# Reordering the small work around a quantised feed-forward layer and a low-rank projection

### What is the reference?

```python
x = x + tanh(g_xattn[0]) * L0_xattn(ln(x), ctx, ctx)        # 32 query heads of 8, 8 key heads
x = x + tanh(g_ffn[0])   * L0_ffn(ln(x), w_gate_up, w_down)
x = x + tanh(g_xattn[1]) * L1_xattn(ln(x), ctx, ...)        # 16 heads, rope on 192 wide queries
x = x + tanh(g_ffn[1])   * L1_ffn(ln(x), 4-bit weights, block scales, LoRA, biases)

def L0_ffn(x, w_gate_up, w_down):       # I = 704
    # q(v): rows of v rounded to 127 steps of their largest magnitude, times that step
    gate, up = split(q(x) @ q(w_gate_up).T)
    return q(silu(gate) * up) @ q(w_down).T

def L1_xattn(h, kv, ...):
    q_big = rope((h @ Wq.T per head) @ w_kc_q)
    scores = (q_big @ W_qr) @ (rope(kv) @ W_kr).T
    return (softmax(scores) @ rope(kv) @ w_kc_kv per head) @ Wo.T

def L1_ffn(x, ...):                     # weights (q - 7.5) * scale of a block of 64
    y = relu(x @ w_up + b_up + x @ a_up @ b_up_lora)
    return y @ w_down + b_down + y @ a_down @ b_down_lora
```

### Which lines change?

- GpSimd casts the selector (`sel`) after VectorE has finished the queries' parts.
- VectorE takes the maxima of w2's two halves in two places: the first after those of w1, the second after `xqm`.
- The split of w1's scales moves from VectorE to GpSimd. w2's scales are no longer split; f32 products with the identity spread them over the partitions, after the first keys.
- ScalarE's Silu table load stands ahead of the first copy of w1; the Exp table load moves from before `fold_T` to after `projected1(1)`.
- The two casts of `lu_b` on ScalarE and the first step on VectorE stand earlier; `up_scales` and `dequant_up` come ahead of the ropes.
- TensorE's order of `fold_out`, `fold_T`, `queries1`, `big` and w2's transposes is changed.
- `xh4` is computed and transposed in two halves.

```diff
 # GpSimd
+            pool.wait_ge(sq_ready, SH)
             gp.tensor_copy(sel, sm[:, 0:SPAIRS].unsqueeze(2).broadcast_to([P, SPAIRS, P])).then_inc(sel_ready, 1)
...
+            gp.tensor_copy(wc_part[:, 0], w1c[:, 1]).then_inc(wc_split, 1)
+            pool.wait_ge(wc_split, 1)
+            gp.tensor_tensor(wc_rest[:], w1c[:, 1], wc_part[:, 0], ALU.subtract).then_inc(wc_split, 1)
+            pool.wait_ge(wc_split, 2)
+            gp.tensor_copy(wc_part[:, 1], wc_rest[:]).then_inc(wc_split, 1)
+            pool.wait_ge(wc_split, 3)
+            gp.tensor_tensor(wc_part[:, 2], wc_rest[:], wc_part[:, 1], ALU.subtract).then_inc(wc_split, 1)
+            power(1)
             pool.wait_ge(w2_scaled, 1)
             gp.tensor_scalar(w2_in[:, 0, :], w2_in[:, 0, :], w2c[:, 2, 0:1], MAGIC, ALU.mult, ALU.add).then_inc(w2q_ready, 1)
-            power(1)
+            pool.wait_ge(w2_scaled, 2)
 # ScalarE
+            act.wait_ge(pool_setup, 7)
+            sc.activation(junk[:, 0:1], junk[:, 1:2], ACT.Silu)
             gate_up_weights(0)
+            gate_up_weights(1)
+            gate_up_weights(2)
             act.wait_ge(wc_rows_full, 1)
             sc.copy(wc_rows[:], wc_rowsT).then_inc(wc_rows_ready, 1)
-            gate_up_weights(1)
-            gate_up_weights(2)
+            gate_up_weights(3)
             gate_up_scales(0)
-            act.wait_ge(pool_setup, 7)
-            sc.activation(junk[:, 0:1], junk[:, 1:2], ACT.Silu)
-            gate_up_weights(3)
+            gate_up_weights(4)
             gate_up_scales(1)
-            gate_up_weights(4)
             gate_up_weights(5)
             gate_up_scales(2)
-            act.wait_ge(w2s_full, 1)
-            act.wait_ge(gates_ready, 2)
-            sc.activation(w2s_b[:], bank[4][:, 0:D], ACT.Copy, scale=tf[:, 0:1]).then_inc(w2s_ready, 1)
+            act.wait_ge(l_lu, 16 * NLU)
+            sc.copy(lu_part[:], lu_b[:]).then_inc(lu_part_ready, 1)
...
             keys1(0)
-            keys1(1)
+            act.wait_ge(w2s_full, 1)
+            act.wait_ge(gates_ready, 2)
+            sc.activation(w2s_b[:], w2s_bank[:, 0:D], ACT.Copy, scale=tf[:, 0:1]).then_inc(w2s_ready, 1)
             down_weights(1)
             down_weights(2)
-            fold_out(0)
+            keys1(1)
 # VectorE
-            row_scales(w2_in, w2c, 0, 2, w2_scaled)
-            dve.wait_ge(w1_scaled, 2)
-            link(v.tensor_copy(wc_part[:, 0], wc[:, 1]))
-            link(v.tensor_tensor(wc_rest[:], wc[:, 1], wc_part[:, 0], ALU.subtract))
-            link(v.tensor_copy(wc_part[:, 1], wc_rest[:]))
-            v.tensor_tensor(wc_part[:, 2], wc_rest[:], wc_part[:, 1], ALU.subtract).then_inc(wc_split, 1)
+            row_scales(w2_in, w2c, 0, 1, w2_scaled)
...
             link(v.tensor_scalar(qx[:, 1:2], qx[:, 0:1], rstd, QEPS, ALU.mult, ALU.max))
+            row_scales(w2_in, w2c, 1, 2, w2_scaled)
...
+            dve.wait_ge(l_const, 32)
+            dve.wait_ge(lu_part_ready, 1)
+            v.scalar_tensor_tensor(lu_b[:], lu_part[:], minus_w2, lu_b[:], ALU.mult, ALU.add).then_inc(lu_rest_ready, 1)
             dve.wait_ge(dn0_full, 1)
...
-            rope(0)
             dve.wait_ge(lu_part_ready, 2)
             v.scalar_tensor_tensor(lu_slots[:], lu_part[:], minus_w3, lu_b[:], ALU.mult, ALU.add).then_inc(lu_ready, 1)
-            rope(1)
             dequant_up(0)
             dequant_up(1)
+            rope(0)
+            rope(1)
+            dequant_up(2)
+            dequant_up(3)
             rope(2)
-            dequant_up(2)
             rope(3)
-            dequant_up(3)
...
-            v.scalar_tensor_tensor(xh4[:], out1, out1_mean, xh3[:], ALU.subtract, ALU.add).then_inc(xh4_ready, 1)
+            for c in range(DC):
+                at = slice(c * P, (c + 1) * P)
+                v.scalar_tensor_tensor(xh4[:, at], out1[:, at], out1_mean, xh3[:, at], ALU.subtract, ALU.add).then_inc(xh4_ready, 1)
 # TensorE
+            def down_scales0():
+                pe.wait_ge(w2_scaled, 2)
+                pe.wait_ge(w1s_ready, 3)
+                for oc in range(2):
+                    ins = mm(w2s_bank[:, oc * P:(oc + 1) * P], w2c[:, 1, oc:oc + 1].broadcast_to([P, P]), ident)
+                ins.then_inc(w2s_full, 1)
...
             down_weights(0)
             keys1()
-            pe.wait_ge(w1s_ready, 3)
-            for h in range(4):
-                fold_out(h)
+            down_scales0()
             pe.wait_ge(gs_ready, 2)
             down_weights(1)
             down_weights(2)
+            pe.wait_ge(w2s_ready, 1)
+            for h in range(4):
+                fold_out(h)
...
-            pe.wait_ge(n2_ready, 2)
-            fold_T(0)
             pe.wait_ge(xh3_ready, 1)
             for c in range(DC):
                 tr(xT3_bank[c], xh3[:, c * P:(c + 1) * P]).then_inc(xT3_full, 1)
-            pe.wait_ge(krT_ready, 2)
-            fold_T(1)
...
+            pe.wait_ge(n2_ready, 2)
+            fold_T(0)
             queries1(0)
+            pe.wait_ge(krT_ready, 2)
+            fold_T(1)
+            queries1(1)
             pe.wait_ge(T_ready, 1)
-            for h in range(8, 12):
-                fold_out(h)
-            queries1(1)
-            for h in range(12, H1):
+            for h in range(8, H1):
                 fold_out(h)
             pe.wait_ge(T_ready, len(TGROUPS))
-            big(0)
-            queries1(2)
-            big(1)
-            queries1(3)
             up_scales(0)
             up_scales(1)
+            queries1(2)
+            pe.wait_ge(up_dequant, 1)
+            big(0)
+            queries1(3)
+            up_scales(2)
+            pe.wait_ge(up_dequant, 2)
+            big(1)
+            up_scales(3)
+            queries1(4)
             big(2)
-            pe.wait_ge(up_dequant, 2)
+            pe.wait_ge(up_dequant, 4)
             projected1(0)
-            up_scales(2)
-            queries1(4)
             big(3)
-            up_scales(3)
             projected1(1)
-            pe.wait_ge(up_dequant, 4)
             scores1(0)
```

More of the change, by code:

```diff
@@ L41 @@
 EARLY = 1
-NWC = OC + 2
-NWP = 3 * NWC
+NWP = 3 * OC
 WROUNDS = (OC + 1) // 2
@@ L108, in stacked_ffn_attention_kernel @@
         ident_b = sb("ident_b", [P, P], BF16)
-        sm = sb("sm", [P, SPAIRS + 4 + NWC])
+        sm = sb("sm", [P, SPAIRS + 4 + OC])
         minus_x2, minus_x3 = (sm[0:XAB, SPAIRS + i:SPAIRS + i + 1] for i in range(2))
@@ L123, in stacked_ffn_attention_kernel @@
         w2s_b = sb("w2s_b", [P, D])
[L124 to L127, removed]
+        w1c, w2c = sb("w1c", [P, 3, OC]), sb("w2c", [P, 3, 2])
+        wc_rest, wc_part = sb("wc_rest", [P, OC]), sb("wc_part", [P, 3, OC], BF16)
+        wc_pick, wc_rows = sb("wc_pick", [NWP, OC], BF16), sb("wc_rows", [NWP, P], BF16)
         Vaug = sb("Vaug", [P, KV, 32])
@@ L281, in stacked_ffn_attention_kernel @@
         NLU = NSLOT + 1 + 3
-        ups_bank = [bank[i] for i in (5, 4, 5, 5)]
+        ups_bank = [bank[i] for i in (6, 7, 5, 4)]
         dns_bank = bank[7]
+        w2s_bank = bank[5]
         scale_bank = [bank[i] for i in (6, 7, 5)]
@@ L398, in _ @@
                              kt2[:].unsqueeze(1).broadcast_to([P, 2, CTX]), ALU.add).then_inc(kr_ready, 1)
+            pool.wait_ge(sq_ready, SH)
             gp.tensor_copy(sel, sm[:, 0:SPAIRS].unsqueeze(2).broadcast_to([P, SPAIRS, P])).then_inc(sel_ready, 1)
-            gp.tensor_copy(wc_pick[:], sm[0:NWP, SPAIRS + 4:SPAIRS + 4 + NWC]).then_inc(pick_ready, 1)
+            gp.tensor_copy(wc_pick[:], sm[0:NWP, SPAIRS + 4:SPAIRS + 4 + OC]).then_inc(pick_ready, 1)
             for t in (ld_a, ld_b, std3):
@@ L549, in _ @@
                 sc.activation(hqT[:, 2 * i:2 * i + 2, :], rope_stack(hqT_bank[i][:, 0:2 * P]), ACT.Copy, bias=-MAGIC).then_inc(hqT_ready[i], 1)
+            fold_out(0)
             fold_out(1)
-            sc.activation(junk[:, 0:1], junk[:, 1:2], ACT.Exp)
+            act.wait_ge(lu_rest_ready, 1)
+            sc.copy(lu_part[:], lu_b[:]).then_inc(lu_part_ready, 1)
             fold_T(0)
-            fold_T(1)
-            act.wait_ge(l_lu, 16 * NLU)
-            sc.copy(lu_part[:], lu_b[:]).then_inc(lu_part_ready, 1)
             def queries1(n):
@@ L580, in contexts1 @@
                 sc.copy(cxT[:, k0 // 2:k1 // 2, :], rope_stack(score_bank[g][:, 0:(k1 - k0) // 2 * P])).then_inc(cxT_ready[g], 1)
-            queries1(0)
             act.wait_ge(l_expand, 16)
             sc.copy(ex[EXB:P].rearrange("p k s -> p (k s)"), ex_in[EXB:P]).then_inc(expand_ready, 1)
+            queries1(0)
+            fold_T(1)
+            queries1(1)
             fold_out(2)
-            queries1(1)
             fold_out(3)
-            act.wait_ge(lu_rest_ready, 1)
-            sc.copy(lu_part[:], lu_b[:]).then_inc(lu_part_ready, 1)
             queries1(2)
             queries1(3)
+            queries1(4)
             projected1(0)
-            queries1(4)
             projected1(1)
+            sc.activation(junk[:, 0:1], junk[:, 1:2], ACT.Exp)
```

(41 more changed lines are left out.)

### What did one profiled run look like?

The page is one execution under the profiler, slowest core; times in us unless marked ns, Lnnn a source line. Parts: engine busy times, 40 slices in busy tenths (PEclk is TensorE's granted clock), DMA queues, the critical chain, the costliest instruction groups (busy, mean ns, idle before and its releaser), DMA issues. The chain is left out here.

```text
span 99.0 us, 1801 instructions; the slowest of 8 cores (96.7 to 99.0 us)
## 1 busy us (share of the span) xinstructions
PE 83.5 (84%) x657; PEld 59.4 (60%) x657; DVE 62.3 (63%) x157; ACT 46.8 (47%) x127; POOL 29.6 (30%) x58
## 2 busy tenths in 40 slices
PE   0795837999848998889999695999989999799990
PEld 0663523415624584558687483898858547589790
DVE  0369997999982594164539956379676972663011
ACT  5023425662897427797982011128839842105110
POOL 5299100299150000004018675054592000100000
PEclk9999998558995559999999999999999999999999
DMA  2699999999999999997400000000000000000001
GB/s 61 110 194 276 254 394 238 248 176 316 399 396 321 312 263 258 359 295 214 175 3 0 7 0 0 0 0 0 7 0 0 0 0 0 0 0 7 0 11 42
DMA packets 5268, 13.21 MB, mean 133 GB/s; under 512 B 1390, under 2 KB 2478, under 8 KB 4876
## 3 DMA queue, kind: packets, MB, share of 16 engines
q1 hardware_dynamic: 5260, 13.10, 46.0%
HBM read 12.97 MB, written 0.13 MB: 132 GB/s over the span
## 5 line engine op out<-in xcount | busy, mean ns | idle before, releaser
L422 POOL TENSOR_TENSOR arena<-arena 96x512 f32<-96x512 f32 x7 | 9.8, 1406 | 10.5 <-DVE arena L798 10.5
L363 POOL TENSOR_TENSOR rv<-rv,neghalf 128x1 f32<-128x1 f32 x4 | 2.2, 558 | 30.4 <-DVE rv L639 30.4
L796 DVE TENSOR_TENSOR arena<-PB,rope_s 96x512 f32<-96x512 f32 x8 | 5.5, 685 | 7.5 <-PE PB L910 7.5
L913 PE MATMUL PA<-cst,arena 128*128 128x128 f32 x48 | 7.5, 283 | 2.2 <-ACT W1T L487 1.4
L910 PE MATMUL PA<-xT,wq_s 128*128 128x128 f32 x64 | 8.9, 281 | 0.0
L910 PE MATMUL PB<-arena,kcq_s 128*96 128x128 f32 x64 | 8.6, 278 | 0.0
L913 PEld LDWEIGHTS PA<-cst,arena 128*128 128x128 f32 x48 | 5.2, 141 | 5.4 <-issue 2.0
L910 PEld LDWEIGHTS PA<-xT,wq_s 128*128 128x128 f32 x64 | 7.8, 191 | 0.9 <-issue 0.6
L910 PE MATMUL PB<-x 128*128 128x256 f32 (+1 forms) x16 | 5.7, 496 | 3.0 <-DMA x<-in_x 3.0
L910 PEld LDWEIGHTS PB<-arena,kcq_s 128*96 128x96 f32 x64 | 7.3, 163 | 1.2 <-ACT arena L559 0.6
L408 POOL TENSOR_SCALAR arena<-arena,wc 128x256 f32<-128x256 f32 x11 | 5.0, 489 | 9.0 <-DVE wc L662 9.0
(11 more groups left out here) (227 smaller groups left out, 191.8 us busy)
## 6 DMA issues: line engine op xcount, KB each, us to landing
wq_s<-in_wq_t SPq DMA_DIRECT2D x4, 512.0 KB, 17.3
kcq_s<-in_kcq SPq DMA_DIRECT2D x4, 384.0 KB, 19.4
wo_s<-in_wo_t SPq DMA_DIRECT2D x2, 512.0 KB, 11.4
wo_s<-in_wo_t SPq DMA_DIRECT2D x1, 1024.0 KB, 13.5
arena<-in_upq_t SPq DMA_DIRECT2D x1, 1024.0 KB, 18.9
arena<-in_dnq_t SPq DMA_DIRECT2D x1, 1024.0 KB, 12.9
arena<-in_w SPq DMA_DIRECT2D x1, 768.0 KB, 7.0
w_in<-in_w SPq DMA_DIRECT2D x1, 704.0 KB, 9.4
```

The lines of the kernel that those rows point to most:

```text
L363: gp.tensor_tensor(rv[n][:, 1:2], rv[n][:, 0:1], neghalf[:], ALU.pow).then_inc(ln_pow, 1)
L422: gp.tensor_tensor(qr[n % QR_RING][0:HALF], qr[n % QR_RING][0:HALF], tt[n % TT_RING][0:HALF], ALU.add).then_inc(qr_ready[n], 1)
L796: v.tensor_tensor(dst, q, cos.unsqueeze(1).broadcast_to([HALF, 2, 2 * P]), ALU.mult)
L913: return nc.tensor.transpose(out_, in_, ident)
```

### How fast was the old version?

| what | value |
|---|---|
| time before, median of 3 runs | 100.35 us (99.96 to 101.7) |
| time of the profiled execution | 100.98 us |
| span of its slowest core (core 6) | 99.0 us; the cores lie between 96.7 and 99.0 us |
| TensorE, VectorE, ScalarE, GpSimd busy | 84%, 63%, 47%, 30% of the span |
| granted TensorE clock, core 6 | 0.57 from 16 to 24 us, 0.93 from 24 to 31, 0.78 from 31 to 44, 1.00 after |
| TensorE busy | 5.11 of 7 us from 24 to 31, 11.76 of 13 from 31 to 44, 15.84 of 18 from 44 to 62, 22.52 of 23 from 62 to 85 |

### What did the forecast say?

TensorE's matrix products were taken to set the end, after waits for ScalarE's w1 copies. Gains of 0.9 + 0.4 + 0.1 = 1.4 us take 100.35 to about 98.9, stated as 98.8 us; range 97.3 to 100.2.

### Did it help?

Faster: a run takes 3.3% less time than it did.

The changed kernel takes 97.19 us (median of 4 runs, 96.55 to 97.66). The kernel before, timed beside it, takes 100.78 us (99.96 to 101.7). The ratio is 0.9666, 95% interval 0.9563 to 0.9769: faster by 3.3%.

The account below looks back on a forecast made before the run.

Parts of the forecast that it names:

- the table load as 0.8 us, with the clock as noise: Before w1's copies: loading Silu's table first gains 0.8 us; TensorE's granted clock may move either way by a microsecond.
- the folds' order as about half of 0.78 us, less 0.3 us for VectorE's lu_b step: Before the down product: new order removes about half the 0.78 us W2T wait; lu_b step can hold dn0 0.3 us.
- Second attention: After xh3: T product adds about 1.0 us, dequantisation waits of 0.81 and 1.13 shrink to one of 0.65; nets 0.4 us.
- VectorE's chain has slack: Before the attention divisions: moving the split to GpSimd and half of w2's maximum behind xqm adds nothing by itself.
- the condition that was named: VectorE's split chain must come early enough for the gain from ScalarE's w1 copies to be had.
- What comes earlier carries through: From 61.04 us the chain that ended last is almost all TensorE, so whatever reaches that point earlier should carry through.
- Selector and halved xh4, 0.1 us: At the end: the moved selector cast and xh4 in two halves give about 0.1 us.
- The way to lose that was named: Load only moves w1's wait, early lu_b cast delays Silu, T product costs 1.1 us: 101.0 us; slower by over 2% 0.05.

### Why was the prediction too small?

**The main cause, worth about half of the gain.** ScalarE's Silu table load of 1.28 us no longer stands among ScalarE's copies of w1. That gives two things: the activations' transposes come 1.0 us earlier in the median, and TensorE's pause of 1.43 us, behind which six of eight cores fell to half clock, shrinks to 0.49 us, so that seven of eight keep the full clock. Made alone in the kernel before, this move gives 98.76 us, a ratio of 0.9821 where the whole change gives 0.9666; undone alone in the changed kernel, it takes the ratio from 0.9666 back to 0.9811. (Made alone it leaves later waits behind which four cores fall, and that eats part of its worth.) The rest is the order of the folds (0.65 us) and the second attention (0.68 us), both below. That the clock follows the pause, and not the order of the work, is shown by the kernel before with three dummy products in that pause: the stretch from the gate products to the last transposes of hq (the quantised inner activations of the first feed-forward) fell from a median of 7.73 us to 6.27 or 6.28 on all eight cores, the kernel by 1.0%.

**Step that failed: the table load as 0.8 us, with the clock as noise.** The prediction put this term at 0.8 us and said that the granted clock may move either way by a microsecond. The direct part was nearly right (1.00 us). The clock part was not noise: of the 1.81 us gained in the median from the gate products to hq's last transposes, 0.35 us is order, since the cores at full clock before had 6.27 us and the changed ones 5.92; the other 1.46 us of the median is clock. The profile before had the evidence: a granted clock of 0.78 from 31 to 44 us on the slowest core, 0.87 to 0.89 on five others and 1.00 on two.

The Trainium skill, on the page "TensorE: Matmul & The Clock Gate", section "What's actually happening", says that idleness gates this clock down and activity releases it, between two levels. The traces agree: in steps of 2 us the clock is 1.00 or 0.50 (2.4 or 1.2 GHz) with mixed steps between, and the lower level stands behind the pauses, though not on every core.

**Step that failed: the folds' order as about half of 0.78 us, less 0.3 us for VectorE's lu_b step.** The forecast was that the new order of the folds of `Wo` and of w2's transposes takes away half of TensorE's wait of 0.78 us before the down product, and that the first step of the split of lu_b, moved ahead on VectorE, costs 0.3 us. The order gave 0.35 + 0.43 = 0.78 us, measured by putting the folds back, and the lu_b step lengthened the stretch from the down product to xh3's transposes by only 0.13 us. The prediction netted 0.1 us where 0.65 was to be had.

**Second attention: right in kind, 0.4 us forecast, 0.68 measured.** With the dequantisation put back between the ropes, the stretch from the first query to the first scores was 16.38 us, against 15.45 before the change and 14.77 after it: 0.93 us more than before, close to the 1.0 us forecast for the first T product (`fold_T`) that now stands behind xh3, and the new order gives 1.61 us back. One wait was left, as forecast, of 0.35 instead of 0.65 us. What was not foreseen: taking away the waits for the dequantisation also kept the clock from falling at about 57 us, worth 1.61 us on six of eight cores in that kernel. The kernel before did not fall there, so this is a loss avoided and no part of the 0.68 us.

**VectorE's chain has slack: right, with the condition that was named.** With the split of w1's scales and both maxima of w2 back on VectorE the kernel took 96.97 us, not slower. But with the table load alone moved in the kernel before, VectorE's xqm (the rounded activations that are then transposed) ended the wait on seven of eight cores, so without the rest of the change this chain would be the next to bind.

**What comes earlier carries through: right.** From the first scores to the last instruction the median core takes 37.96 us before and 37.99 after. The chain there is not almost all TensorE, as the prediction read it: the page before gives it 29% of the span as TensorE and 6% as VectorE.

**Selector and halved xh4, 0.1 us: not borne out at the end.** With xh4 made in two halves, the stretch from the first scores to its transposes is 0.14 us shorter, but on the slowest cores the rest grew from 11.24 us (85.43 to the last VectorE instruction at 96.67) to 11.41 (81.64 to 93.05): TensorE now waits for std3, a column made from the last norm's statistics, which start 0.65 us behind the start of xh4 where they started 0.52 us behind it. One row of the changed kernel's timeline:

```profile
84.05 0.14 PEld L914 LDWEIGHTS PA<-cst,std 128*32 128x32 f32 x2 [0.31 <-DVE std L893]
```

The later selector cast does free VectorE: on the slowest core of each trace the 128x384 cast beside it took 1.19 us before and takes 0.35 now. Before, it started inside GpSimd's cast of 1.04 us (8.34 to 9.38 us) and ended 0.21 us behind it. From the normalised x to the first attention's value products the medians are 14.01 and 13.90 us, with a spread of 13.1 to 14.7 us over the cores before; its worth at the end stays open.

The Trainium skill, page "SBUF — State Buffer", section "Who interferes with whom", says that a VectorE cast in a two-port mode and GpSimd shut each other out for a whole instruction. The 1.19 against 0.35 us agree with it; whether this cast ran in such a mode, the trace does not tell.

**The way to lose that was named** (the load only moves the wait, the early lu_b cast holds up the Silu, the T product costs in full) came only in its last part, 0.93 us. In front of w1's copies TensorE does wait 0.34 to 0.78 us for ScalarE now, but six cores before had waited 0.34 to 0.94 us close by for VectorE's split. The Silu was not held up: ScalarE idles 0.66 to 0.86 us in front of it, waiting for VectorE.

**Still open:** which cores fall. The pause before was 1.42 or 1.43 us on all cores, yet two kept the full clock, and kept it behind the later waits of 0.81 and 1.13 us too; core 2 of the changed kernel fell with a pause of 0.49 us. The low clock from 16 to 24 us stands in both kernels (0.51 to 0.66 before, 0.50 to 0.65 after), and no run looks at it. No run puts the selector, the halved xh4 or the Exp table load back alone.

### What carries over to other kernels?

When a short pause of TensorE is followed by a lower granted clock, count the slow stretch behind it as part of the pause's price, and read that price by comparing cores that fell with cores that did not. A few dummy products in the pause tell cheaply whether the clock or the order is to blame. Look at the later pauses too: with the first one gone, some cores fell behind the next. And read the clock stage by stage, as its mean over the span can stay where it was.

### What did the runs show of the hardware that was not expected?

- In the kernel before, a TensorE pause of 1.43 us was followed by half clock on six of eight cores, at a cost of 1.3 to 2.3 us each (7.54 to 8.59 us against 6.27).
- The fall moves on: with only the table load moved, four of eight cores fell at about 58 us, where none of the kernel before did, and lost about 1.6 us. That the missing first fall is what brings the second is not shown.
